# Attention, experts and a recurrent cell in one pipeline: operands laid out by the host, 32-column tiles, a third halving on GpSimd, new orders

### What is the reference?

```python
x = x + L0_attention(layernorm(x), ctx, ctx)   # 16 heads of 8, with biases
x = x + L0_experts(layernorm(x))               # 8 experts 128x128x128, top 2 by a gate
x = x + L1_attention(layernorm(x), ctx, ctx)   # 16 heads, no biases
x = x + L1_cell(layernorm(x))                  # all rows read the state after the last sequence
...
def step(c, xt):                               # xt: one sequence, 64 rows
    ft = sigmoid(xt @ wf.T + c @ uf.T + bf)
    it = sigmoid(xt @ wi.T + c @ ui.T + bi)
    gt = tanh(xt @ wc.T + c @ uc.T + bc)
    return ft * c + it * gt, None
c_final, _ = lax.scan(step, c0, x)
h = tanh(einsum('tbi,oi->tbo', x, wo) + c_final @ uo.T + bo)
```

### What does the change do?

The host lays out the inputs: the context comes already turned, so the turn on TensorE and its copy on ScalarE go; weights come turned, in seven blocks, so 13 turns of weights at the start go; output is stored in a layout that the host turns back. The cell's steps and the values are computed in tiles of 32 columns where they had 64. The product of the cell's inputs with `wo` leaves the loop: half of it is made in eight groups of four tiles in the last iterations, half in the end. ScalarE writes the cell's normed tiles into `cx` by a copy of their own and widens the reciprocals in one instruction where it had two. GpSimd halves the softmax numerators a third time, so VectorE sums 8 values where it summed 16. The lags, the order on every engine, the order of the PSUM banks and the end are new; the pipeline has 80 iterations. In the end VectorE, TensorE and GpSimd share the adding of the last state.

```diff
-TAIL = [("dve", 4), ("pe", 4)] * 7 + [("dve", 4), ("pe", 2), ("dve", 2)]
...
+TAIL = [("dve", 0, 2), ("pe", 32, 4), ("pool", 2, 4), ("pe", 36, 4), ("pool", 6, 4), ("pe", 40, 4), ("pool", 10, 4),
+        ("pe", 44, 4), ("pool", 14, 4), ("pe", 48, 4), ("pool", 18, 4), ("pe", 52, 4), ("pool", 22, 4),
+        ("pe", 56, 4), ("pool", 26, 4), ("pe", 60, 4), ("pool", 30, 2)]
...
 
...
-       "ET2": 4, "qc": 2, "cT": 1, "ex0": 3, "re0": 2, "wd": 4, "gB": 2, "ET3": 4, "ET1": 3, "ex2": 3,
...
-USES = [("pv", "aT", 5, "A", 1, 1), ("yb", "acc", 3, "F", 8, 1), ("y0", "acc", 3, "F", 8, 5),
-        ("turnw", "weT", 2, "F", 1, 1), ("turnx", "xT", 1, "N", 1, 1), ("e0", "ET0", 4, "A", 1, 1),
-        ("wx", "xo", 2, "Z", 1, 1), ("y1", "xm", 3, "F", 1, 1), ("e2", "ET2", 4, "A", 1, 1),
-        ("q", "qT", 2, "A", 1, 1), ("gate", "sc", 1, "F", 1, 1), ("ctx", "cT", 1, "C", 1, 1),
-        ("p", "xa", 5, "A", 1, 1), ("h0", "hT0", 2, "F", 1, 1), ("e3", "ET3", 4, "A", 1, 1),
+FIRST, LAST = 0, NT + 16
+SPAN = {"C": (0, NT), "N": (0, NT + L3), "A": (0, NT + L2), "F": (L1, NT), "Z": (L3, NT),
...
-            square(2)
-            square(3)
-            heads("L1_xattn_Wk", wk1[:, :]).then_inc(sig("in_kv1"), 16)
-            heads("L1_xattn_Wv", wT[:, WV1, :]).then_inc(sig("in_kv1"), 16)
-            load_x(1)
-            load_c(1)
-            for c in (2, 3):
+            load_weights(e, 1)
...
-            heads("L1_xattn_Wq", wq1[:, :]).then_inc(sig("in_q1"), 16)
-            for n in range(4, 13):
-                square(n)
...
+                    e.wait_ge(sig("in_w0"), 16)
+                if t == starts[chunk[t]]:
+                    e.wait_ge(sig(f"in_c{chunk[t]}"), 16)
...
                 for s in range(2):
                     for h in range(2):
-                        o = b[64 * h:64 * h + 64, :].rearrange("p (l c) -> p l c", l=2)[:, :, 128 + 64 * s:192 + 64 * s]
-                        m = e.matmul(o, cx[:, t, 64 * s:64 * s + 64], wv[:, h, :, :, :], start=True, stop=True,
-                                     skip_group_check=True)
+                        for u in (0, 32):
+                            o = b[64 * h + u:64 * h + u + 32, :].rearrange("p (l c) -> p l c", l=2)
+                            m = e.matmul(o[:, :, 128 + 64 * s:192 + 64 * s], cx[:, t, 64 * s + u:64 * s + u + 32],
+                                         wv[:, h, :, :, :], start=True, stop=True, skip_group_check=True)
                 m.then_inc(sig("kv"), 1)
...
             def out_inputs(i):
-                t = i - LAG["wx"] - L3
-                if not on(t):
+                j = i - LAG["wx"]
+                g = j - SPAN["W"][0]
+                if not 0 <= g < SPAN["W"][1]:
                     return
                 b = bank(i, "wx")
+                e.wait_ge(sig("xT"), 4 * g + 4 + L3)
+                for k in range(4):
+                    m = e.matmul(b[:, 128 * k:128 * k + 128], cx[:, 4 * g + k, :], wT[:, WX, :], start=True, stop=True,
+                                 skip_group_check=True)
+                m.then_inc(sig("wx"), 1)
...
                 for n, w in enumerate((UF, UI, UC)):
-                    for g in (0, 64):
-                        m = e.matmul(lstm[g:g + 64, 128 * n + o:128 * n + o + 64], wT[:, w, g:g + 64],
+                    for g in (0, 32, 64, 96):
+                        m = e.matmul(lstm[g:g + 32, 128 * n + o:128 * n + o + 64], wT[:, w, g:g + 32],
                                      CG[:, k % 3, 0:64], start=False, stop=True, skip_group_check=True)
                 m.then_inc(sig("z"), 1)
...
-            e.wait_ge(sig("in_const"), 16)
-            turn_weights(0)
...
+            def inputs_share(m):
+                k, lo = mine[m]
+                if m >= 5:
+                    e.wait_ge(sig("out"), mine[m - 5][0] + 1)
+                e.wait_ge(sig("xT"), lo + 4 + L3)
+                for n in range(4):
+                    e.matmul(banks[m % 5][:, 128 * n:128 * n + 128], cx[:, lo + n, :], wT[:, WX, :], start=(n == 0),
+                             stop=False, skip_group_check=True)
+            def cell_share(m):
+                e.matmul(banks[m % 5][:, :].rearrange("p (t d) -> p t d", t=4), ident,
+                         cU[:, :].unsqueeze(1).to_broadcast([P, 4, 128]), start=False, stop=True,
+                         skip_group_check=True).then_inc(sig("pre_pe"), 1)
...
-                values(i)
-                expert_bias(i)
-                experts(i, 0)
+                step(i, 1)
+                gate(i)
+                turn_e(i, 2)
                 turn_w(i)
-                turn_x(i)
-                turn_e(i, 0)
+                turn_r(i)
                 out_inputs(i)
-                experts(i, 1)
-                turn_e(i, 2)
-                query(i)
-                gate(i)
-                ctx_turn(i)
-                project(i)
                 hidden(i, 0)
-                turn_e(i, 3)
                 turn_e(i, 1)
-                step(i, 1)
                 scores(i)
                 hidden(i, 1)
                 cell_inputs(i)
-                turn_r(i)
+                expert_bias(i)
                 keys_values(i)
                 step(i, 0)
-            mine, lo = [], 0
-            for adder, n in TAIL:
-                if adder == "pe":
-                    mine.append((lo, n))
-                lo += n
-            def share(k, part):
-                lo, n = mine[k]
-                src = cx[:, lo:lo + n, :] if part == 0 else cU[:, :].unsqueeze(1).to_broadcast([P, n, 128])
-                return e.matmul(banks[k % 7][:, 0:128 * n], ident, src, start=(part == 0), stop=(part == 1),
-                                skip_group_check=True)
+                values(i)
+                experts(i, 0)
+                turn_e(i, 3)
+                turn_x(i)
+                turn_e(i, 0)
+                experts(i, 1)
+                project(i)
+                query(i)
+            for _, reader, _, chain, step, first in USES:
+                e.wait_ge(sig(reader), step * (SPAN[chain][1] - 1) + first)
+            for n in (6, 5):
+                e.matmul(banks[n][:, 0:128], ident, bo1, start=True, stop=False, skip_group_check=True)
+            inputs_share(0)
...
-            share(0, 0)
+            for n in (5, 6):
+                for g in (0, 64):
+                    m = e.matmul(banks[n][g:g + 64, 0:128], c_end, wT[:, UO, :], start=False, stop=True,
+                                 skip_group_check=True)
+                m.then_inc(sig("uo"), 1)
+            for m in range(1, 5):
+                inputs_share(m)
             e.wait_ge(sig("cU"), 1)
-            for k in range(len(mine)):
-                share(k, 1).then_inc(sig("pre_pe"), 1)
-                if k >= 6:
-                    e.wait_ge(sig("tanh"), [n for n, (adder, _) in enumerate(TAIL) if adder == "pe"][k - 6] + 1)
-                if k + 1 < len(mine):
-                    share(k + 1, 0)
+            for m in range(len(mine)):
+                if m >= 5:
+                    inputs_share(m)
+                cell_share(m)
...
-            def turn_weights(g):
-                lo, n, factor = TURNS[g]
-                e.wait_ge(sig("wturn"), g + 1)
-                e.activation(wT[:, lo:lo + n, :], lstm[:, 0:128 * n].rearrange("p (n k) -> p n k", n=n), ACT.Copy,
-                             scale=factor).then_inc(sig("wT"), 1)
-            def ctx_turn(i):
-                t = i - LAG["cT"]
-                if not on(t):
-                    return
-                b = bank_of("ctx", t)
-                e.wait_ge(sig("ctx"), t + 1)
-                e.activation(cx[:, t, :], b[:, 0:128], ACT.Copy).then_inc(sig("cT"), 1)
...
-                e.activation(xT[:, j % 2, lo:hi, :], b[:, 128 * lo:128 * hi].rearrange("p (k n) -> p k n", k=hi - lo),
-                             ACT.Copy).then_inc(sig("xT"), 1)
+                end = min(hi, 3)
+                if lo < end:
+                    m = e.activation(xT[:, j % 2, lo:end, :],
+                                     b[:, 128 * lo:128 * end].rearrange("p (k n) -> p k n", k=end - lo), ACT.Copy)
+                if hi == 4:
+                    m = e.activation(cx[:, j - L3, :], b[:, 384:512], ACT.Copy)
+                m.then_inc(sig("xT"), 1)
...
-                for c in range(lo, hi):
-                    m = e.activation(rd[:, j % 2, c, :].rearrange("p (r h d) -> p r h d", r=4, d=8),
-                                     ri[:, j % 2, :, 4 * c:4 * c + 4].unsqueeze(3).to_broadcast([P, 4, 4, 8]), ACT.Copy)
-                m.then_inc(sig("rd"), 1)
+                e.activation(rd[:, j % 2, lo:hi, :].rearrange("p c (n d) -> p (c n) d", d=8),
+                             ri[:, j % 2, lo:hi, :, :].rearrange("p c r h -> p (c r h)").unsqueeze(2).to_broadcast(
+                                 [P, 16 * (hi - lo), 8]), ACT.Copy).then_inc(sig("rd"), 1)
...
-                t = i - LAG["xo"] - L3
-                if not on(t):
-                    return
```

(256 more changed lines are left out.)

207 lines of the change are left out of this document (68 added, 139 removed), and 21 rows, old and new, of tables (LAG, USES).

### What does the profiler show before the change?

One profiled execution on the slowest core, in us unless ns is written; L12 is line 12 of the kernel. 1 busy time (PEld: TensorE's weight loads), 2 busy tenths in 40 slices (PEclk: granted clock), 3 DMA queues, 4 the chain that ended last, 5 costly groups with the idle time before them and its releaser, 6 DMA issues.

```text
span 898.3 us, 37855 instructions
## 1 busy us (share of the span) xinstructions
PE 855.6 (95%) x13299; PEld 757.5 (84%) x13299; DVE 809.9 (90%) x2974; ACT 805.3 (90%) x2607; POOL 622.3 (69%) x1094
## 2 busy tenths in 40 slices
PE   5799999999999999999999999999999999999866
PEld 3577889999999999999999999999999999888553
DVE  2879999999999999999999999999999999988837
ACT  4688999999999999999999999999999999888744
POOL 4667777777777877777777877777777877666610
PEclk9999999999999999999999999999999999999988
DMA  6850000000000000000000000000000000000006
GB/s 128 211 144 1 3 3 3 3 3 3 3 3 3 3 3 3 3 4 2 4 3 3 3 3 3 3 3 3 3 3 3 3 3 3 3 3 3 3 2 187
DMA packets 37993, 17.36 MB, mean 19 GB/s; under 512 B 9176, under 2 KB 37792, under 8 KB 37808
## 3 DMA queue, kind: packets, MB, share of 16 engines
q1 hardware_dynamic: 37248, 14.67, 6.5%
q0 software_dynamic: 128, 0.07, 0.2%
q10 hardware_dynamic: 432, 0.21, 0.1%
HBM read 10.74 MB, written 4.19 MB: 17 GB/s over the span
## 4 chain that ended last, share of the span: by engine, by line
PE 85%; DVE 7%; issue 3%; ACT 3%; SPq 1%; POOL 1%; DMA 0%; DVEq 0%; ACTq 0%; POOLq 0%
PE ps L417 13%; PE ps L438 12%; PE ps L348 11%; PE ps L333 7%; PE ps L378 7%; PE ps L485 6%; PE ps L472 5%; PE ps L288 4%; PE ps L300 3%; PE ps L394 3%; PE ps L313 3%; PE ps L460 2%; PE ps L281 2%; PE ps L282 1%; PE ps L359 1%
## 5 line engine op out<-in xcount | busy, mean ns | idle before, releaser
L1120 POOL TENSOR_TENSOR h<-Ex 128x512 f32<-128x512 f32 (+1 forms) x144 | 166.9, 1159 | 35.1 <-issue 16.8
L840 DVE TENSOR_REDUCE mx<-ps 128x8 f32<-128x512 f32 (+1 forms) x288 | 172.8, 621 | 8.1 <-PE ps L333 7.9
L1104 POOL TENSOR_TENSOR rs<-ve,half 128x4 f32<-128x4 f32 (+3 forms) x77 | 70.3, 913 | 157.4 <-DVE ve L830 157.4
L854 DVE TENSOR_TENSOR Ex<-ps,mx 128x512 f32<-128x512 f32 (+1 forms) x288 | 173.7, 623 | 2.5
L647 ACT ACTIVATE Ex<-Ex 128x512 f32<-128x512 f32 (+1 forms) x288 | 175.1, 611 | 0.0
L967 DVE SCALAR_TENSOR_TENSOR acc<-ps,we,acc 128x128 f32<-128x128 f32 x448 | 155.3, 347 | 19.5 <-PE ps L438 3.5
L699 ACT ACTIVATE hT<-ps,col 128x128 f32<-128x128 f32 x512 | 147.2, 378 | 27.3 <-PE ps L417 27.0
L658 ACT ACTIVATE ET<-ps 128x512 f32<-128x512 f32 (+1 forms) x288 | 152.7, 568 | 8.3 <-PE ps L348 3.1
L348 PE MATMUL ps<-cst,Ex 128*128 128x128 f32 x1024 | 148.4, 274 | 1.4 <-DVE x L967 0.9
L417 PEld LDWEIGHTS ps<-xT,w 128*128 128x128 f32 x1024 | 124.3, 191 | 24.9 <-issue 22.3
L417 PE MATMUL ps<-xT,w 128*128 128x128 f32 x1024 | 141.8, 281 | 0.2 <-ACT hT L699 0.2
(11 more groups left out here) (114 smaller groups left out, 1893.2 us busy)
## 6 DMA issues: line engine op xcount, KB each, us to landing
out_dram<-x SPq DMA_DIRECT2D x15, 256.0 KB, 2.7
x<-in_x_dram SPq DMA_DIRECT2D x7, 512.0 KB, 7.1
cx<-in_ctx_dram SPq DMA_DIRECT2D x7, 512.0 KB, 7.5
w<-in_L_ffn_W_dram SPq DMA_DIRECT2D x2, 512.0 KB, 5.5
x<-in_x_dram SPq DMA_DIRECT2D x1, 256.0 KB, 3.1
cx<-in_ctx_dram SPq DMA_DIRECT2D x1, 256.0 KB, 3.4
out_dram<-x SPq DMA_DIRECT2D x2, 128.0 KB, 3.0
b<-in_L_ffn_b_dram SPq DMA_DIRECT2D x9, 4.0 KB
```

The lines of the kernel that those rows point to most:

```text
L840: e.tensor_reduce(mx[:, j % 2, r, 4 * lo:4 * hi], b[:, 256 * lo:256 * hi].rearrange("p (j k) -> p j k", k=64), AX.X, ALU.max).then_inc(sig ...
L854: e.tensor_tensor(Ex[:, j % 2, r, 256 * lo:256 * hi].rearrange("p (j k) -> p j k", k=64), b[:, 256 * lo:256 * hi].rearrange("p (j k) -> p ...
L1120: e.tensor_tensor(u, v[:, :, :, 0:32], v[:, :, :, 32:64], ALU.add).then_inc(sig("half1"), 1)
```

### How long did it take before?

| measured before | value |
|---|---|
| runs, us | 901.02, 901.38, 899.47 (median 901.02) |
| the profiled execution, us | 900.26 |
| its span, us | 898.3 |
| busy in the span: TensorE, VectorE, ScalarE, GpSimd, us | 855.6, 809.9, 805.3, 622.3 |
| the same from 400 to 500 us | 100.00, 95.31, 96.07, 74.50 |
| chain that ended last | TensorE 85%, VectorE 7%, issue 3%, ScalarE 3% |
| last cell state ready, us of the span | 876.8 |

### Faster or slower?

The kernel now needs 3.6% less time.

The changed kernel takes 868.6 us (866.81 to 869.99) beside 901.2 us, a ratio of 0.964 with an interval of 0.9617 to 0.9663: 32.6 us less. The spans of the profiled executions differ by 31.0 us, 867.3 for 898.3.

What follows compares the result with a forecast made beforehand. TensorE was taken as the bound at 12.5 us an iteration, moving to three nearly equal engines at 11.85 us. Savings of 33 + 7 + 4 + 2 = 46 us gave 855 us, between 838 and 874.

Steps and rivals of the forecast that it cites:

- the full stretch: Iterations with all engines loaded, TensorE the bound at 12.5 us each: period to fall 0.65 us, 33 us over 51 iterations.
- The parts taken out: On TensorE, per iteration: turning the context was to save 0.31 us and the product with wo 0.37 us.
- The gain from 32-column tiles: On TensorE, per iteration: the cell's steps were to take 0.27 us less, the values perhaps 0.15 less.
- The three engines: Per iteration: TensorE at 11.4 us, ScalarE 11.5, VectorE 11.6, nearly the same load, with 11.85 us taken for the period.
- TensorE's term: TensorE's saving per iteration from parts removed and narrower tiles: 1.1 us, leaving a TensorE bound of 11.4 us.
- Start: Before the loop: losing 13 turns of weights and small transfers was to save about 4 us.
- part-filled iterations: The 16 half-filled iterations beside the full ones: perhaps 7 us saved.
- The end: After the loop: VectorE drops eight shares of 0.60 us, 4 to 5 us, counted as 2 for TensorE's products with wo.

### Why the forecast had the direction and missed the full stretch by half

The main cause of the 32.6 us: one iteration of the full stretch, which TensorE's sequence sets, fell from 12.63 to 12.29 us on the mean, since the context's turn and the product with wo left that sequence, narrow tiles shortened it by 0.15 us, and new orders let the shorter sequence through. Over the 48 periods between iterations 15 and 63 this gives 16.1 of the 31.0 us by which the spans differ; the stretches ahead of and behind them give 7.8 us each, and the end takes 0.7 us back. What those 15.6 us come from was not taken apart.

**TensorE bounds the full stretch: shown for the changed kernel, nearly so for the kernel before.** Leaving out two of eight expert products in the changed kernel lowered the period by 0.24 us and the time by 14.5 us, to 854.1, while giving VectorE its longer sum back (two halvings for three) left the time at 868.7 us. In the kernel before TensorE is shown busy for 100 us of 100, but 0.11 us of each iteration is a wait for VectorE's last difference, which frees the PSUM bank of the turned expert weights. The ends of matmuls are modelled, so such a wait doesn't show in the busy share. The forecast read that share as TensorE's work alone.

**The parts taken out were over-sized.** The forecast took 0.31 us for the context's turn and 0.37 for the product with wo, each group's busy time divided by eight iterations. From start to start in the timeline they took 0.15 and 0.27 us. A modelled end overlaps the next group, and a group of one or two records carries that overlap in full. 0.68 us was 0.42 by the starts. Even that was too much for the old order: with both parts left out of the kernel before, the projection behind the gate took 0.53 us for 0.44, so the turn was worth 0.06 us there and both parts 0.33.

**The gain from 32-column tiles was priced wrongly.** The forecast took 45 ns for a record in 64 columns and 17 in 32, from groups of 12 and 64 records, and expected 0.42 us a period. With 64-column tiles put back the period grew by 0.15 us and the kernel took 876.9 us. And that is mostly not the width of each product. With the values alone at 64 columns, so that a 64-column group stands ahead of a 32-column step, it took 877.4 us, just as much. Two thirds of the 0.15 us come since values, step and attention's values then stand in one row at one width: the step goes from 0.45 to 0.35 us. The Trainium skill states in TensorEngine Tiling (Array Packing), under Key Properties, that a change of tiling mode drains TensorE: "Mode switching requires drain". The 0.1 us at each change of width in this case agrees with it. The Trainium skill, on that page under Theoretical Speedup, gives up to 2 times for a small dimension of 64 and up to 4 for one of 32; from 64 to 32 columns the steps went from 8.7 to 8.5 us of busy time.

**A cost was left out.** The forecast had nothing for a change of width. The new order on TensorE sets one half-step alone between full products, and the queries ahead of it and the gate behind it take 0.20 us more together. Moved next to the scores, the 0.20 us came back and the kernel still took 893.3 us, since the cell's update then came too late for its next inputs, for which TensorE waited over 0.4 us an iteration. The place that costs TensorE 0.20 us saves a wait that costs more.

**The three engines did not meet at 11.85 us.** The forecast added TensorE up to 11.4 us, ScalarE to 11.5 and VectorE to 11.6 and took 11.85, with no reason for the last 0.25. TensorE stays at 12.28; so the third halving, which shortens VectorE's sum from 668 to 409 ns, buys nothing there. The next bound shows at 12.04 us, once TensorE has 0.44 us less. The step that failed is thus TensorE's term, 1.10 us forecast and 0.35 measured; it made the full stretch 33 us in the forecast and 16.1 in fact.

**What the new orders do was not in the sum at all.** With the context's turn and the product with wo left out of the kernel before, in its old orders, the kernel took 892.7 us and the period fell by 0.15 us of the 0.33 that TensorE's sequence gave up; with 32-column tiles as well it took 893.5 us, though TensorE's groups were 0.15 us shorter still. The traces show where the time went: TensorE's queries wait for VectorE's sum of the fourth expert, 0.17 us an iteration, and with narrow tiles the turn of the experts' weights waits another 0.15 us for VectorE's last difference. VectorE is 96.5% busy there, with four sums of experts in a row at 0.38 us each. The changed order puts other work between them, 0.26 us from a sum to the work behind it. So in the old orders VectorE held TensorE up, and the new ones let TensorE's shorter sequence through. That VectorE's own work set 12.48 us, and not its place in the old orders and lags, stays open: the run meant to show it, with the third halving added, got slower, 905.7 us, since TensorE then waited for GpSimd's keys. No run had the new orders with the old work.

**Start over-sized, part-filled iterations under-sized.** The forecast had 4 us for the start and 7 for the part-filled iterations, 11 in all. Measured were 2.0 us up to iteration 6 and 13.6 in the other part-filled ones, 15.6 in all. Leaving out the two parts in the kernel before moved iteration 15 by only 1.1 us of the 7.8, so most of it is the layout of inputs, the turned weights, the halving, the lags or the orders. These were not taken apart.

**The end: wrong in sign.** VectorE did lose its shares of 0.60 us, for which the forecast counted 2 us after an allowance for TensorE. But eight groups of products with wo at 0.89 us and eight shares of the state at 0.86 us stand in a row on TensorE, which then sets the end: 22.1 us from the last cell state for 21.5.

The total, 46 us forecast and 32.6 measured, hides these misses in part: the full stretch gave 17 us less than forecast, the start and the part-filled iterations 4.6 us more, for reasons that the forecast did not have. That much of its nearness is luck.

### What carries over to other kernels?

Price a TensorE group that is to go by the difference of starts in the timeline, never by its share of overlapping busy time; here the latter was 0.68 us for 0.42. Then look at what will stand side by side once it is gone: 0.42 was worth 0.33 in the old order. And don't take a TensorE share of 100% for a TensorE without waits: compare a group's starts with those of the same group elsewhere, and the end of the instruction that frees its PSUM bank with its start. Look at which groups stand next to each other: narrow tiles pay when they save a change of width, and cost 0.1 us at each one they add. And where three engines are over 95% busy, taking work from one gives its full worth only if the fixed orders of the others let it through; measure it with the work left out before building the real thing.

### What did the runs show of the hardware?

- A change between full products and narrow tiles, or from 64 to 32 columns, took about 0.1 us each time: queries 0.54 us for 0.45, gate 0.25 for 0.15, a step of 64 columns ahead of values of 32 0.45 for 0.35, values of 64 columns 0.59 ahead of a step of 32 and 0.49 ahead of one of 64.
- Between the same neighbours a step took nearly the same time in 12 records of 64 columns (0.50 us) as in 24 of 32 (0.47).
- On VectorE a 128x128 sum that needs the one right before it took 0.38 us from start to start on the mean of four, and 0.26 with an independent instruction behind it.
- TensorE was shown busy for 100.00 us of 100 in a run in which two waits for VectorE cost it 0.28 us of every iteration of 12.48.
